# The opening of a gated linear attention layer in another order: loads, low rank, gates and values

## The chip, the cores and the metric

One core of a Trainium2 chip. TensorE (PE) multiplies and writes to PSUM, eight banks of 128 x 512 words; VectorE (DVE) and ScalarE (ACT) read PSUM and the on-chip memory (SBUF) and write either; GpSimd (POOL) works on SBUF; SyncE (SP), ACT and POOL issue DMAs. Each engine has its own instruction list and takes it in order; engines wait for one another by semaphores. The metric is the device time of one execution in microseconds.

## What is computed

A decoder block over x of 2 x 1024 rows of 256: gated linear attention, cross attention over selected context rows, then an attention and mixture-of-experts layer, each followed by a layer norm. The change lies in the first part. The reference for it, cut:

```python
q = (x @ Wq); k = (x @ Wk); v = (x @ Wv)                  # 16 heads; q, k: 8 wide, v: 16 wide
gk = jax.nn.log_sigmoid(x @ Wgk1 @ Wgk2 + bgk2) / 16.0    # Wgk1 is 256 x 16, the low rank
h = h * jnp.exp(gk)[..., None] + kt[..., None] * vt[..., None, :]   # scan over 1024 steps
ot = jnp.einsum('bhk,bhkv->bhv', qt * scale, h)
g = x @ Wg;  o = rmsnorm(o) * gnw * (g * sigmoid(g));  out = o @ Wo
```

The indices (2 x 1024 x 64 whole numbers) select the context rows of the cross attention; they are wrapped and clamped to 0..63 and turned in the opening, too.

## The kernel before

Everything of this stage is one block in `front`. The layout is channels on partitions and time on the free axis, so that one DVE scan instruction (L495) runs 1024 steps for 128 key channels at once. The scan is done once per value channel j (16) and batch (2): 32 rounds `jj`, each of `product` (L490: value rows times k), `state` (L495, the scan) and `output` (L500: times q). `values` on PE (L301) spreads one value row over the key channels with a selection matrix `sel`, from the value products' two parts `vparts`; `turned_values(n)` (L287) makes those for eight j at a time, `parts_hi` and `parts_lo` (L483) split them.

Products are made in three passes of FP32R: weights and rows are each split into a high part (ACT copies, rounding) and a low part (DVE subtracts): `Wlp`, `Wqp`, `Wkp`, `Wvp`, `Wgp` for the weights, `XTp` for the turned rows. `T0` and `T1` name PE's transposes of the first two blocks of 512 rows (L112), `low` the product with Wgk1, `lowT` its copy in SBUF (under the name `c_L` in the trace), `gate` the product with Wgk2 (L268, FP32). On ACT, `gate`, `gate_exp`, `gate_ln` and `gate_decay` make the decay from it: z with its bias, |z|, exp(-|z|), ln(1 + that); DVE's `log_sigmoid` (L480) makes min(z, 0) minus that logarithm, the step called `u`, and ACT exp(u/16).

The order of all engines is written out by hand: each engine's list is the text of its function, and steps are numbered on one semaphore per engine (`S` for PE, `A` for ACT, `V` for DVE), so that a wait for a step is a wait for all steps before it. On PE the opening is T0, T1, low, the first half of q, gate, k, value products, the second half of q, the transposes of the indices, `values` 0 and 1, and then round by round. ACT issues the loads of the weights (L580 to L584), five of which count on one semaphore `s_w`, and its first copy waits for all five. SP issues the blocks of x and both index loads (`load_indices`); behind each index load it waits until that has landed. POOL makes constants and loads the weights of later parts.

## Time and profile before

| | us |
|---|---|
| median of 3 runs | 1491.06 (1490.15 to 1491.69) |
| profiled execution, its own time | 1497.14 |
| its span | 1495.4 |
| PE, DVE, ACT, POOL busy | 1370.9, 961.5, 640.1, 119.0 |

Rows of a timeline give the start in the span, the length and, in brackets, how long the engine sat idle before it and what ended that. Consecutive instructions of a line are merged into one row with their count, so a row's length divided by its count is the cost of one only where they follow one another closely.

### The profile page before, as it was taken

The page shows a single profiled execution, that of the slowest core. Times are in us where ns is not written, and L with a number is a line of the kernel's source. Part 1 is how long each engine was busy: PE and PEld are TensorE (multiplying, and loading weights), DVE is VectorE, ACT ScalarE, POOL GpSimd, SP SyncE. Part 2 cuts the span into 40 slices and gives each one's busy share as a digit, 9 for nine tenths or more (in the row PEclk, how much of TensorE's full clock was granted, in tenths as well). Part 3 has the DMA queues.
Part 4 walks back from the last instruction along what each step waited for, and adds up shares of the span by engine and source line. Part 5 has one row for each costly group of instructions (what it writes and reads, how often), then busy time and mean ns, then how long its engine had stood idle before and what let it go on. Part 6 is the DMA issues. An engine that isn't in the chain of part 4 may idle for free.

```text
span 1495.4 us, 21622 instructions
## 1 busy us (share of the span) xinstructions
PE 1370.9 (92%) x8950; PEld 1076.4 (72%) x8950; DVE 961.5 (64%) x1455; ACT 640.1 (43%) x919; POOL 119.0 (8%) x180
## 2 busy tenths in 40 slices
PE   7786658998879999998899999999999999999997
PEld 5363436666655555555689898999999999999996
DVE  5999966686777777863566664554554545555455
ACT  4577563234336766766432342332322322223232
POOL 4000020000403322321000000000000000000000
PEclk9998878999879999998799999999999999999999
DMA  4000001001432111111200000110000100000001
GB/s 128 1 1 1 0 0 33 0 1 61 147 114 53 44 44 54 49 46 29 84 3 1 1 1 1 57 38 20 28 29 1 57 1 29 29 1 29 0 15 43
DMA packets 35985, 47.62 MB, mean 32 GB/s; under 512 B 8360, under 2 KB 23184, under 8 KB 35888
## 3 DMA queue, kind: packets, MB, share of 16 engines
q1 hardware_dynamic: 33392, 43.70, 9.8%
q0 software_dynamic: 960, 1.73, 0.4%
q8 instruction: 71, 1.16, 0.3%
q10 hardware_dynamic: 1536, 0.81, 0.2%
q14 instruction: 26, 0.21, 0.0%
HBM read 35.47 MB, written 10.49 MB: 31 GB/s over the span
## 4 chain that ended last, share of the span: by engine, by line
PE 49%; DVE 2%; DMA 0%; issue 0%; ACT 0%; DVEq 0%
PE PS L2279 24%; PE PS L2266 23%; PE PS L120 1%; PE PS L2091 1%; PE PS L112 0%; PE PS L2057 0%; PE PS L2079 0%; DVE X L2377 0%; DVE r_st L2137 0%; DVE r_on L2154 0%; DVE r_on L2134 0%; DMA x_b1r<-L_ffn_e_b 0%; DVE X L2141 0%; PE PS L2085 0%; DVE x_mid L2371 0%
## 5 line engine op out<-in xcount | busy, mean ns | idle before, releaser
L2279 PEld LDWEIGHTS PS<-x_w,x_mid 128*128 128x128 f32 x3072 | 402.6, 191 | 21.0
L2279 PE MATMUL PS<-x_w,x_mid 128*128 128x256 f32 x3072 | 408.6, 283 | 0.0
L2266 PE MATMUL PS<-x_h,x_w 128*128 128x512 f32 x1536 | 403.5, 398 | 0.3 <-ACT x_b L2324 0.3
L2322 ACT ACTIVATE x_g<-PS,x_b 128x512 f32<-128x512 f32 x256 | 176.6, 690 | 505.7 <-PE PS L2266 505.4
L2266 PEld LDWEIGHTS PS<-x_h,x_w 128*128 128x128 f32 x1536 | 275.0, 191 | 48.0 <-issue 1.3
L2369 DVE CAST x_mid<-x_g 128x512 fp32r<-128x512 f32 x256 | 109.0, 426 | 305.1 <-ACT x_g L2322 304.5
L1918 DVE TENSOR_REDUCE a_M<-PS 128x2 f32<-128x1024 f32 (+1 forms) x144 | 171.9, 1222 | 64.4 <-PE PS L1678 32.9
L2371 DVE TENSOR_TENSOR x_mid<-x_g,x_mid 128x512 fp32r<-128x512 f32 x256 | 177.2, 692 | 8.8
L1876 ACT ACTIVATE f_parts<-PS 128x512 f32<-128x512 f32 x256 | 142.8, 599 | 77.8 <-PE PS L1728 42.7
L1750 PE MATMUL PS<-f_parts,aV 128*32 128x256 f32 (+2 forms) x1024 | 84.0, 402 | 0.5
L1728 PE MATMUL PS<-aQ,aK 64*128 64x512 f32 x192 | 78.8, 476 | 4.2 <-ACT f_parts L1876 3.5
L495 DVE TENSOR_TENSOR_SCAN qh<-decay,qh 128x1024 f32<-128x1024 f32 x32 | 73.0, 2280 | 0.0
L1728 PEld LDWEIGHTS PS<-aQ,aK 64*128 64x128 f32 x192 | 32.4, 189 | 55.0 <-issue 29.4
L632 ACT ACTIVATE c_hot<-c_idxT,c_cid 128x1024 bf16<-128x1024 bf16 x65 | 70.1, 1138 | 0.0
L2377 DVE SCALAR_TENSOR_TENSOR X<-PS,w_all,X 128x256 f32<-128x256 f32 x128 | 61.0, 478 | 1.8 <-PE PS L2279 1.6
L1674 PE MATMUL PS<-aK,aQ 64*128 64x128 f32 (+3 forms) x256 | 47.5, 358 | 12.2 <-DVE a_M L1918 6.1
L301 PE MATMUL PS<-vparts,g_sel 128*128 128x512 f32 x128 | 40.7, 446 | 12.8 <-DVE qh L490 12.5
L1663 PE MATMUL PS<-aK,aQ 64*128 64x512 f32 x128 | 51.3, 491 | 0.9 <-DVE a_M L1918 0.9
L1566 POOL TENSOR_SCALAR_AFFINE_SELECT f_parts<-f_parts 128x512 f32<-128x512 f32 x48 | 31.4, 654 | 225.4 <-ACT f_parts L1876 223.6
L2048 DVE TENSOR_TENSOR x_w<-x_raw,x_w 128x1024 fp32r<-128x1024 f32 x32 | 39.2, 1227 | 9.5 <-ACT x_w L2043 9.5
L1674 PEld LDWEIGHTS PS<-aK,aQ 64*128 64x128 f32 x256 | 29.1, 195 | 19.5 <-DVE a_M L1918 7.9
L1750 PEld LDWEIGHTS PS<-f_parts,aV 128*32 128x32 f32 x1024 | 21.0, 110 | 29.0 <-issue 21.8
(337 smaller groups left out, 1635.2 us busy)
## 6 DMA issues: line engine op xcount, KB each, us to landing
x_raw<-L_ffn_e_w SPq DMA_DIRECT2D x32, 512.0 KB, 3.8
qk_parts<-f_parts SPq DMA_DIRECT2D x16, 512.0 KB, 2.8
aK<-qk_parts SPq DMA_DIRECT2D x96, 64.0 KB, 2.6
aQ<-qk_parts SPq DMA_DIRECT2D x96, 64.0 KB, 2.6
X<-x SPq DMA_DIRECT2D x4, 512.0 KB, 5.0
out<-X SPq DMA_DIRECT2D x4, 512.0 KB, 2.9
O<-itok_BxSx SPq DMA_DIRECT2D x2, 256.0 KB, 6.3
c_Kblk<-L_attn_Wv ACTq DMA_DIRECT2D x1, 256.0 KB, 5.7
```

The source lines that it names most:

```text
L495: e.tensor_tensor_scan(qh[:, jj % RQ, :], decay[:, batch(jj // HD)], qh[:, jj % RQ, :], 0.0, ALU.mult, ALU.add).then_inc(s_h, 1)
L632: e.activation(hot[:, n % RS, :], self.idxT[:, :], ACT.Sign, bias=self.cid[:, c:c + 1], scale=2.0).then_inc(s_sg, 1)
L1674: e.matmul(bank[r2][:, c0:c0 + w], Q[q][R, s, tile(t)], K[q][R, s, k0:k0 + w], start=c0 == 0, stop=False)
L1728: last = e.matmul(bank, K[q][R, s, tile(TB * h if kind == "k0" else kind)], Q[q][R, s, q0:q0 + BLK], start=True, stop=True)
L1750: last = e.matmul(PS[32 * j:32 * j + 32, 7, dst:dst + w], Vs[m % 2][:, kt, j, :], x, start=k in (0, 3) and half == 0, stop=k in (2, NQD - ...
L1876: e.activation(buf[k][:, j, :], PS[:, 4 + b % 3, :], ACT.Exp).then_inc(A.sem, 1)
L1918: e.tensor_reduce(dst, src, AX.X, ALU.max, negate=True).then_inc(VC.sem, 1)
L2266: last = e.matmul(PS[:, f % 2, :], w1[n % 2][u][:, kt, f * P:(f + 1) * P], self.rows(v, k)[:, kt, :], start=m == 0 and kt == 0, stop=m == ...
L2279: last = e.matmul(out, mid[u][:, f % RM, t * P:(t + 1) * P], w2[n % 2][v][:, f, :], start=f == 0 and m == 0 and t % 2 == 0, stop=f == NF - ...
L2322: e.activation(g[s % RG][:, :], PS[:, f % 2, :], ACT.Gelu, bias=b1[:, n, f:f + 1]).then_inc(A.sem, 1)
L2369: e.tensor_copy(mid[0][:, f % RM, :], g[s % RG][:, :]).then_inc(V.sem, 1)
L2371: e.tensor_tensor(mid[1][:, f % RM, :], g[s % RG][:, :], mid[0][:, f % RM, :].bitcast(F32), ALU.subtract).then_inc(V.sem, 1)
```

## The change

It touches `front`, `load_indices` and nothing behind them.

- *Loads:* ACT issues Wgk1, Wv, Wgk2, bgk2, Wk, Wq, Wg in this order, each with its own semaphore or one for two; each user waits for its own. SP does not wait behind the index loads any more.
- *Unread products:* PE multiplies the identity by itself ten times into a PSUM bank that nobody reads, as soon as the identity is made.
- *Low rank:* its copy to SBUF goes to ACT, in two halves of 512 columns, each released by its own half of the products.
- *Gates from PSUM:* in the first batch ACT takes the absolute value with its bias straight from PSUM; DVE makes min(z + bias, 0) from PSUM and later subtracts the logarithm from that.
- *Values between:* one half of the value products stands ahead of the gate product and one behind; `values(0)` stands ahead of q, which is done in one piece.

The core of the diff:

```diff
@@ PE
+                e.wait_ge(C.sem, C.at("ident"))
+                for _ in range(10):
+                    e.matmul(PS[:, 7, 0:P], ident[:, :], ident[:, :], start=True, stop=True)
...
-                e.wait_ge(V.sem, V.at("w"))
+                e.wait_ge(V.sem, V.at("wl"))
                 low(0, 4)
...
+                e.wait_ge(A.sem, A.at("low0b"))
+                e.wait_ge(s_gk, 16 * 2)
                 gate(4)
...
-                e.wait_ge(A.sem, A.at("z0"))
+                e.wait_ge(V.sem, V.at("zmin0"))
@@ DVE
+                    if i == 0:
+                        e.tensor_tensor(z[:, :], z[:, :], decay[:, batch(0)], ALU.subtract).then_inc(V.sem, 1)
+                        return
...
-                e.wait_ge(S.sem, S.at("low0"))
-                e.tensor_copy(lowT, PS[0:LOW, 4:6, :].rearrange("p b n -> p (b n)")).then_inc(V.sem, 1)
...
+                e.wait_ge(A.sem, A.at("abs0"))
+                e.tensor_scalar(z[:, :], wide(4), bgk2[:, 0:1], 0.0, ALU.add, ALU.min).then_inc(V.sem, 1)
@@ ACT
+                    if i == 0:
+                        e.wait_ge(s_gk, 16 * 2)
+                        e.activation(decay[:, batch(0)], wide(b0), ACT.Abs, bias=bgk2[:, 0:1]).then_inc(A.sem, 1)
+                        return
...
+                def low_copy(half):
+                    cols = slice(half * BLK, (half + 1) * BLK)
+                    e.wait_ge(S.sem, S.at(f"low0{'ab'[half]}"))
+                    e.activation(lowT[:, cols], PS[0:LOW, 4 + half, :], ACT.Copy).then_inc(A.sem, 1)
...
+                low_copy(0)
+                e.wait_ge(s_wqk, 16 * 2)
+                e.activation(Wkp[0][:, :, :], Wk, ACT.Copy)
+                e.activation(Wqp[0][:, :, :], Wq, ACT.Copy).then_inc(A.sem, 1)
+                low_copy(1)
@@ load_indices (SP)
             e.dma_start(idx[:, :, b, :], a["itok_BxSx64_0_2047"][b].rearrange("(t p) k -> p t k", p=P)).then_inc(s_i, 16)
-            e.wait_ge(s_i, 16 * (b + 1))
```

PE's list before, from the low rank's products to the first value rows (`g_...` and `gs_...` are the semaphores waited for):

```order
L259 MATMUL PS<-XTp,Wqp 128x512 x6
L268 MATMUL PS<-c_L,Wgk 128x512 [waits g_dve]
L268 MATMUL PS<-c_L,Wgk 128x512
L259 MATMUL PS<-XTp,Wkp 128x512 x12
L287 MATMUL PS<-XTp,Wvp 128x512 [waits g_dve]
L287 MATMUL PS<-XTp,Wvp 128x512 x11
L259 MATMUL PS<-XTp,Wqp 128x512 x6
L350 MATMUL PS<-ident,O 128x128 [waits g_act,g_dve]
L350 MATMUL PS<-ident,O 128x128 x7
L301 MATMUL PS<-vparts,g_sel 128x512 [waits gs_lo,cs_pool]
L301 MATMUL PS<-vparts,g_sel 128x512 x3
```

and now:

```order
L288 MATMUL PS<-XTp,Wvp 128x512 [waits g_dve]
L288 MATMUL PS<-XTp,Wvp 128x512 x5
L269 MATMUL PS<-c_L,Wgk 128x512 [waits g_gk,g_act]
L269 MATMUL PS<-c_L,Wgk 128x512
L288 MATMUL PS<-XTp,Wvp 128x512 x6
L259 MATMUL PS<-XTp,Wkp 128x512 [waits g_dve]
L259 MATMUL PS<-XTp,Wkp 128x512 x11
L303 MATMUL PS<-vparts,g_sel 128x512 [waits gs_lo,cs_pool]
L303 MATMUL PS<-vparts,g_sel 128x512 x3
L259 MATMUL PS<-XTp,Wqp 128x512 x12
L359 MATMUL PS<-ident,O 128x128 [waits g_dve]
L359 MATMUL PS<-ident,O 128x128 x7
```

The q products (`Wqp`) went from two places, beside the copy of the low rank and behind the value products, to one place behind the first `values` (L303); half of the value products came ahead of the gate product.

DVE's list before, from the low part of Wg to the first scan (V, O and the index input share buffers by name):

```order
L474 TENSOR_TENSOR Wgp<-c_Kblk,Wgp 128x512 [waits g_act]
L519 TENSOR_SCALAR V<-O 128x1024 [waits c_i]
L521 TENSOR_TENSOR O<-V,O 128x1024 [waits g_dve]
L523 TENSOR_SCALAR O<-O 128x1024 [waits g_dve]
L525 COPY KT<-PS 128x1024 [waits g_pe]
L527 CAST vparts<-PS 128x1024 [waits gs_vt]
L483 TENSOR_TENSOR vparts<-PS,vparts 128x1024 [waits gs_hi]
L480 SCALAR_TENSOR_TENSOR z<-z,decay 128x1024 [waits g_act]
L490 TENSOR_TENSOR qh<-PS,KT 128x1024 [waits gs_v,g_dve]
L495 SCALAR_TENSOR_TENSOR qh<-decay,qh 128x1024 [waits g_act,gs_kv]
```

and now:

```order
L527 TENSOR_SCALAR V<-O 128x1024 [waits c_i]
L529 TENSOR_TENSOR O<-V,O 128x1024 [waits g_dve]
L531 TENSOR_SCALAR O<-O 128x1024 [waits g_dve]
L482 TENSOR_TENSOR Wgp<-c_Kblk,Wgp 128x512 [waits g_act]
L535 TENSOR_SCALAR z<-PS,bgk 128x1024 [waits g_act]
L537 CAST vparts<-PS 128x1024 [waits gs_vt]
L494 TENSOR_TENSOR vparts<-PS,vparts 128x1024 [waits gs_hi]
L489 TENSOR_TENSOR z<-z,decay 128x1024 [waits g_act]
L541 COPY KT<-PS 128x1024 [waits g_pe]
L501 TENSOR_TENSOR qh<-PS,KT 128x1024 [waits gs_v,g_dve]
L506 SCALAR_TENSOR_TENSOR qh<-decay,qh 128x1024 [waits g_act,gs_kv]
```

The three index operations (L527 to L531) and Wg stand ahead of a new operation on `z` from PSUM, and the copy of k went from ahead of the value parts to behind `u` (L489).

## Rows read from the trace of the kernel before

**Rows 1.** The page's first line.

```profile
span 1495.4 us, 21622 instructions
```

**Rows 2.** Busy us (instructions) by stretch: PE, PEld, DVE, ACT, POOL, then clock, DMA.

```profile
31.00:80.00 49.00, 38.18 (x220) 23.62 (x221) 48.62 (x34) 29.93 (x30) 0.00 (x0) 0.97 0.00 1
...
120.00:160.00 40.00, 25.49 (x121) 15.65 (x122) 37.21 (x37) 24.92 (x30) 0.00 (x0) 0.82 0.00 0
```

**Rows 3.** Timeline of VectorE (DVE): start us, us, engine, line, operation.

```profile
10.90 2.35 DVE L477 TENSOR_TENSOR XTp<-PS,XTp 128x1024 fp32r<-128x1024 f32 x2
...
18.60 0.67 DVE L474 TENSOR_TENSOR Wgp<-c_Kblk,Wgp 128x512 fp32r<-128x512 f32 x1
...
19.21 0.70 DVE L519 TENSOR_SCALAR V<-O 128x1024 f32<-128x1024 int32 x1
...
21.20 0.69 DVE L523 TENSOR_SCALAR O<-O 128x1024 f32<-128x1024 f32 x1
...
30.98 2.29 DVE L495 TENSOR_TENSOR_SCAN qh<-decay,qh 128x1024 f32<-128x1024 f32 x1
...
40.34 1.22 DVE L483 TENSOR_TENSOR vparts<-PS,vparts 128x1024 fp32r<-128x1024 f32 x1 [0.38 <-ACT vparts L617]
```

**Rows 4.** Timeline of TensorE (PE), 5 to 40 us.

```profile
5.11 1.94 PE L112 MATMUL PS<-ident,X 128*128 128x128 f32 x8 [5.11 <-DMA X<-x]
...
7.28 1.88 PE L112 MATMUL PS<-ident,X 128*128 128x128 f32 x8 [0.23 <-DMA X<-x]
...
12.27 4.49 PE L259 MATMUL PS<-XTp,Wlp 128*16 128x512 f32 x12 [3.11 <-DVE XTp L477]
...
18.08 1.98 PE L268 MATMUL PS<-c_L,Wgk 16*128 16x512 f32 x4
...
27.00 1.04 PE L350 MATMUL PS<-ident,O 128*128 128x128 f32 x8
...
31.56 3.08 PE L278 MATMUL PS<-Wgp,XTp 128*128 128x256 f32 x24 [1.03 <-ACT QT L609]
...
34.48 2.02 PE L301 MATMUL PS<-vparts,g_sel 128*128 128x512 f32 x8
...
36.34 2.91 PE L287 MATMUL PS<-XTp,Wvp 128*128 128x512 f32 x12
```

**Rows 5.** Timeline of ScalarE (ACT), 9 to 26 us.

```profile
9.12 0.23 ACT L635 ACTIVATE Wlp<-c_Kblk 128x32 fp32r<-128x32 f32 x1 [2.84 <-DMA bgk<-L_attn_bgk]
...
9.86 1.92 ACT L590 ACTIVATE XTp<-PS 128x1024 fp32r<-128x1024 f32 x2
...
20.10 1.12 ACT L595 ACTIVATE z<-PS,bgk 128x1024 f32<-128x1024 f32 x1 [7.19 <-PE PS L268]
...
23.43 1.28 ACT L603 ACT_TABLE_LOAD   x1
24.72 1.06 ACT L603 ACTIVATE decay<-decay 128x1024 f32<-128x1024 f32 x1
```

**Rows 6.** DMA queues, 5 to 6 us: packets, MB, share (q1 SP, q10 ACT).

```profile
q1 hardware_dynamic: 238, 0.24, 74.1%
q10 hardware_dynamic: 216, 0.11, 37.6%
```

**Rows 7.** Timeline from 186 to 194 us, PE and DVE.

```profile
186.01 3.64 PE L308 MATMUL PS<-qh,headsum 128*32 128x512 f32 x16 [6.36 <-ACT X L802]
...
189.79 1.22 DVE L490 TENSOR_TENSOR qh<-PS,KT 128x1024 f32<-128x1024 f32 x1 [2.18 <-PE PS L308]
...
193.40 0.61 PE L446 MATMUL PS<-decay 128*128 128x128 f32 x4
```

**Rows 8.** Timeline of SyncE's (SP's) DMA issues, 1 to 16 us.

```profile
1.86 7.36 SPq L833 DMA_DIRECT2D O<-itok_BxSx  x2
...
14.58 0.92 SPq L230 DMA_DIRECT2D X<-x  x2
```

**Rows 9.** DMA queues from 10 to 11 us; q0 is POOL's.

```profile
q0 software_dynamic: 117, 0.36, 107.3%
```

More of the change, by code:

```diff
@@ L264, in low @@
                         last = project(Wlp, half, PS[0:LOW, b0 + half, :])
-                    last.then_inc(S.sem, 1)
+                        if half or not i:
+                            last.then_inc(S.sem, 1)
                 def gate(b0):
@@ L281, in output_gates, with turned_values @@
                     last.then_inc(S.sem, 1)
-                def turned_values(n):
+                def turned_values(n, halves=range(2)):
                     g = n % 2
-                    for half in range(2):
+                    for half in halves:
                         for m, (u, v) in enumerate(PASSES):
@@ L288, in turned_values @@
                                                 start=m == 0 and kt == 0, stop=m == 2 and kt == KD - 1)
-                    last.then_inc(s_vt, 1)
+                    if 1 in halves:
+                        last.then_inc(s_vt, 1)
                 def values(jj):
@@ L337, in _ @@
                     self.transposes(e, X, k, (2 * k, 2 * k + 1)).then_inc(S.sem, 1)
-                e.wait_ge(V.sem, V.at("w"))
+                e.wait_ge(V.sem, V.at("wl"))
                 low(0, 4)
-                project(Wqp, 0, PS[:, 6, :])
-                e.wait_ge(V.sem, V.at("low0"))
+                e.wait_ge(V.sem, V.at("wv"))
+                turned_values(0, (0,))
+                e.wait_ge(A.sem, A.at("low0b"))
+                e.wait_ge(s_gk, 16 * 2)
                 gate(4)
+                turned_values(0, (1,))
+                e.wait_ge(V.sem, V.at("wqk"))
                 both(Wkp, 2)
-                e.wait_ge(V.sem, V.at("wv"))
-                turned_values(0)
-                project(Wqp, 1, PS[:, 7, :]).then_inc(S.sem, 1)
+                values(0)
+                both(Wqp, 6)
                 e.wait_ge(V.sem, V.at("clamp"))
-                e.wait_ge(A.sem, A.at("z0"))
+                e.wait_ge(V.sem, V.at("zmin0"))
                 for t in range(T // P):
@@ L351, in _ @@
                 last.then_inc(S.sem, 1)
-                values(0)
                 values(1)
@@ L515, in _ @@
                 last.then_inc(V.sem, 1)
-                e.wait_ge(A.sem, A.at("wg"))
-                weights_lo(Wg, Wgp).then_inc(V.sem, 1)
+                e.wait_ge(A.sem, A.at("wqk"))
+                weights_lo(Wk, Wkp)
+                weights_lo(Wq, Wqp).then_inc(V.sem, 1)
                 e.wait_ge(self.s_i, 16 * B)
@@ L529, in _ @@
                 log_sigmoid(0)
+                e.wait_ge(S.sem, S.at("k0"))
+                e.tensor_copy(KT[:, batch(0)], wide(2)).then_inc(V.sem, 1)
                 e.wait_ge(V.sem, V.at("k0"))
@@ L578, in _ @@
             def _(e):
-                for t, w in ((Wl, "Wgk1"), (Wq, "Wq"), (Wk, "Wk")):
-                    e.dma_start(t, a["L0_attn_" + w].rearrange("(k p) n -> p k n", p=P)).then_inc(s_w, 16)
-                e.dma_start(Wgk2[:, :], a["L0_attn_Wgk2"]).then_inc(s_w, 16)
-                e.dma_start(bgk2[:, :], a["L0_attn_bgk2"].rearrange("(p o) -> p o", o=1)).then_inc(s_w, 16)
-                e.dma_start(Wv, a["L0_attn_Wv"].rearrange("(k p) n -> p k n", p=P)).then_inc(s_wv, 16)
-                e.dma_start(Wg, a["L0_attn_Wg"].rearrange("(k p) n -> p k n", p=P)).then_inc(s_wg, 16)
+                load = lambda t, w, sem: e.dma_start(t, a["L0_attn_" + w].rearrange("(k p) n -> p k n", p=P)).then_inc(sem, 16)
+                load(Wl, "Wgk1", s_wl)
+                load(Wv, "Wv", s_wv)
+                e.dma_start(Wgk2[:, :], a["L0_attn_Wgk2"]).then_inc(s_gk, 16)
+                e.dma_start(bgk2[:, :], a["L0_attn_bgk2"].rearrange("(p o) -> p o", o=1)).then_inc(s_gk, 16)
+                load(Wk, "Wk", s_wqk)
+                load(Wq, "Wq", s_wqk)
+                load(Wg, "Wg", s_wg)
                 e.sem_inc(A.sem, 1)
@@ L632, in signs @@
                         e.activation(hot[:, n % RS, :], self.idxT[:, :], ACT.Sign, bias=self.cid[:, c:c + 1], scale=2.0).then_inc(s_sg, 1)
-                e.wait_ge(s_w, 16 * 5)
-                for w, parts in ((Wl, Wlp), (Wq, Wqp), (Wk, Wkp)):
-                    last = e.activation(parts[0][:, :, :], w, ACT.Copy)
-                last.then_inc(A.sem, 1)
+                def low_copy(half):
+                    cols = slice(half * BLK, (half + 1) * BLK)
+                    e.wait_ge(S.sem, S.at(f"low0{'ab'[half]}"))
+                    e.activation(lowT[:, cols], PS[0:LOW, 4 + half, :], ACT.Copy).then_inc(A.sem, 1)
+                e.wait_ge(s_wl, 16)
+                e.activation(Wlp[0][:, :, :], Wl, ACT.Copy).then_inc(A.sem, 1)
                 x_hi(0, 0)
```

21 lines of the change are left out of this document (9 added, 12 removed).

## The prediction

> **What bounds the kernel now.** I read the views in this order: the page's first lines for the span, the busy time by stretch, and then the timeline of the first 42 us, engine by engine. The profiled execution has a span of 1495.4 us [rows 1] and took 1497.14 us; the median of the runs is 1491.06 us. The change touches only the opening, so the question is by how much everything behind it moves up, and I subtract that shift from the median. A measurement of this kernel tells about 0.2% (3 us) from no change.
>
> From 31 to 80 us DVE is busy for 48.62 of 49 us [rows 2]. It is one line of scan, product and output per value channel, 32 times, which begins with the first scan at 30.98 us [rows 3]. The one hole in it is 0.38 us ahead of the second group's value parts at 40.34 us [rows 3]; from there to 80 us DVE never waits. So there are two anchors: the first scan (30.98) and that subtraction (40.34). What counts for the end is the later of them: all that follows hangs on it, since loads, signs and sums are released by these same steps.
>
> In front of 30.98 the path is this. ACT sits idle 2.84 us until bgk has landed and copies three weights at 9.12, though the transposes of the first rows were through at 7.05 [rows 4, 5]. It turns to them at 9.86, DVE subtracts, PE starts the low rank's products at 12.27 and needs 4.49 us for 12 of them [rows 3 to 5]. Then come the copy, the gate product at 18.08, z at 20.10, DVE's work on the indices and the value parts, and the scan.
>
> **The change part by part**, in times of the profile.
>
> *Loads waited for by need.* The copy of Wgk1 alone is a small piece of ACT's work, done before the first transposes end. ACT no longer stands in front of them. The value weights go second on ACT's queue. Their rows are 1 KB where those of Wq are 512 B, while X's second block is still in transit: from 5 to 6 us the two queues move 238 and 216 packets [rows 6], nearly one for one. With equal packets X's share falls from two thirds to a half. It moves 0.24 MB in that microsecond; I let its second block land 0.5 us later, at 7.8 instead of 7.28, with 0 and 1 us as bounds. The DMA page of the Trainium skill (DMA: Bandwidth & Descriptors, section Queues, rings and completion order) says that an engine goes round robin between its queue rows, packet by packet. These rows agree; by the page the delay stays, and with shares by bytes it would be 0.
>
> *Unread products while rows load.* Ten FP32 products of the identity can start at about 1.7 us. The nearest row has two such products in 0.61 us at full rate [rows 7], so ten are 3.1 us, or 6.1 at half rate. They end between 4.8 and 7.8. The transposes now run at the slow level: eight take 1.94 us, against 1.04 for eight at 27 us [rows 4]. (The granted clock shown there is 1.00, but the durations are nearly those of the 1.2 GHz level; I go by the durations.) I take an end of 6.1, since the clock should rise under them. Then T0 is 6.1 to 7.1, as before, and T1 7.8 to 8.8, against 9.16 before. The products themselves are read by nobody; their price is what they delay, 0 to 2.8 us.
>
> *Rows to the low rank.* T1 8.8, high part by 9.9, low part by 11.1 (1.92 and 2.35 us for two each, [rows 3, 5]). Its first half is ready at 9.5 (8.2 + one subtraction), the second half's six products start at 11.1 and end at 12.5, at 2.91 / 12 = 0.24 us each (the second value products at 36.34, [rows 4]). Before it was 12.27 + 4.49 = 16.8.
>
> *Copies by halves.* They go from DVE to ACT; a half is half of the 1024 columns that ACT moves in 0.96 us (two in 1.92, [rows 5]), so 0.5 to 0.6 us. The first lies beside the second half's products, and six value products lie beside the second copy (12.6 to 13.2). ACT's copies of Wk and Wq stand between, but are through by then. The six end at 13.95, so PE does not wait for the copy. If that cover were gone, 0.7 us would show. The gate product takes 1.98 us [rows 4], to 15.95.
>
> *Gates from PSUM.* Before: bias into z (1.12 us), then the absolute value of z. Now the absolute value is taken straight from PSUM, and DVE takes bias and minimum from PSUM itself. ACT: 16.0 to 17.1, exp 1.06, table load 1.28, ln 1.06 [rows 5], so 20.5. That saves one operation of ACT's and adds one of about 1.22 us to DVE.
>
> *The indices.* The wait between SP's two index loads goes, so blocks 2 and 3 of the rows queue behind the second one from about 8 us, not from 14.58 [rows 8]. DVE's three operations on the indices and the low part of Wg run from 19.21 to 21.89, plus 0.67: 3.35 us [rows 3]. They now stand ahead of the minimum, so everything of DVE's depends on that landing. Bounds of it: 10.5, if it follows the first as closely as that follows X's second block (the first is in by 9.22, when SP has issued the second, [rows 8]); DVE would then be free of weights only at 13.1. And 14.6 as now: from 10 to 11 us POOL's loads alone keep all engines busy [rows 9], in packets of 3 KB on the mean against 256 B of an index row. I take 13.8, nearer the landing as it was, because all queues have the same bytes to move before it. 13.8 + 3.35 = 17.15 us for the minimum, which is when ACT releases it too (17.1).
>
> *Values between.* DVE then has minimum, high part, low part: 3 x 1.22 [rows 3], to 20.8. Behind them follow u (ln was ready at 20.5), the copy of k and the first product, 3 x 1.2 more, so the first scan starts at 24.4: **6.6 us earlier**.
>
> PE, however, is released at 20.8 by the low part and then has a longer list ahead of the second value group: values(0) 0.93, q 2.91, eight transposes 1.04, values(1) 0.93, output gates 2.92, values(2) and (3) 1.86, the second value products 2.91 [rows 4]. That is 13.5 us, to 34.35. ACT's high part follows, and DVE's subtraction 1.09 us after PE ended, as it does now (36.34 + 2.91 = 39.25, 40.34, [rows 3, 4]). So the second anchor comes at 35.45: **4.9 us earlier**. DVE would have arrived there 8.98 us after the first scan, at 33.4, and waits 2.0 us instead of 0.38. The q products, whose first half was done in the shade of the copy before, now lie all on PE's path; that is where 1.7 us of the first shift stay.
>
> Sum: 1491.06 - 4.9 = **1486.2 us** (profiled: 1492.2).
>
> **The rivals.**
> (a) *The first scan's shift is kept.* PE's list is shorter than my sum (spacings below the durations that I used) or indices are early. Then 6.6: 1484.5. For it: 12 products are spaced less than they last. Against: the hole of 0.38 us shows that PE and ACT are already the later ones there.
> (b) *Half rate in the low rank's products.* PE has a hole between T1's end (8.8) and 9.5; if the clock falls or never rose, the 12 products need 4.49 us as now, not 2.9, and the gate twice 1.98 at worst. That gives 1.6 to 3.5 us back: gain 3.3 to 1.4, 1487.8 to 1489.7. Speaks for it: in the present trace these products ran slow right after 16 transposes [rows 4]. Against: the hole is 0.7 us now, and was 3.11. The TensorE page (Trainium skill, TensorE: Matmul & The Clock Gate, Part 4) says that transposes don't count as activity for the clock gate. By it the clock would fall between the unread products and 9.5 us, which is this rival's time. The trace neither confirms nor excludes it, since a long idle stretch lies between.
> (c) *The unread products or the loads cost what they were to save.* They end at 7.8 at half rate, T0 and T1 run on to 11.6 instead of 8.8, and the gain is 4.9 - 2.8 = 2.1: 1489.0. In this case the change does not do what it says. Indices at 14.6 alone take 0.8 off: 1487.0.
> (d) *Slower.* The place is the stage from 120 us on, where PE runs and rests in turn: mean clock 0.82 from 120 to 160 us [rows 2]. A group of head sums at half rate takes 3.64 us, and DVE then waits 2.18 for it [rows 7]. A program shifted by 5 us may meet such stretches in other places. Three more of them at 2.18 us eat 6.5 us, more than the gain: that is the point from which it decides, and seven give 15.3 - 4.9 = 10.4 us slower, 1501.5. Against: the three runs before lie within 1.5 us, so the pattern is either stable or costs little on average.
>
> **How the numbers follow.** Forecast with all of its small bounds (X 0 to 1 us, indices 10.5 to 14.6, spacings) 0.50; (a) 0.14; (b) 0.14; (c) 0.12; (d) and losses of its kind 0.10, half of them by over 0.2%. Range: (a) reaches 1484.5, and with early indices 1483.5; (b) and (c) reach 1489.7. I take 1483.5 to 1489.5, which leaves out most of (d) and the ends of (a) and (b). Faster by over 0.2% means a gain above 3.0: the forecast, (a), more than half of (b), some of (c): 0.75. Within 0.2%: the rest of (b) and (c), half of (d): 0.20. Slower by over 0.2%: 0.05.
>
> **What would show it.** In the profile of the changed kernel: T0 at about 6.1 with 1.04 us for eight; low products from 9.5 at 0.24 us spacing, ended at 12.5; the gate product at 13.95; minimum at 17.2, released by the indices or ACT; first scan at 24.4; a wait of about 2 us of DVE's ahead of the second value parts at 35.4, and after that the same rows as before, 4.9 us earlier (the head sums of 186.01 at 181.1). I am wrong if the low products last 4 us, if the index operations start after 14.6, or if the second anchor's shift is there and the end's is not.

## The result, and the profile after

| | before | after |
|---|---|---|
| median, run side by side (6 runs each) | 1491.38 us | 1486.41 us |
| profiled execution, its own time | 1497.14 us | 1486.53 us |
| its span | 1495.4 us | 1484.8 us |
| last scan starts at | 200.21 us | 195.73 us |

The ratio of the medians is 0.9964, with a 95% interval of 0.9952 to 0.9976. The medians differ by 4.97 us, and the interval runs from 3.6 to 7.2 us. The forecast was 4.9 us and 1486.2. It is faster by more than the 0.2% that can be told from no change.

The two profiled spans differ by 10.6 us, twice as much as the medians. The last scan accounts for 4.5 us of that. The other 6.1 lie behind it, in code that the change does not touch, and most of them are the profiled execution of before, which took 5.8 us more than its own median. Read the first 200 us of two profiles against each other, and not their spans.

The page's first line of the kernel after, which answers to [rows 1]:

```profile
span 1484.8 us, 21664 instructions
```

Busy time by stretch of the kernel after, columns as in [rows 2]. The second row is the stretch with the lowered clock, which shows 0.76 where it was 0.82; nothing came of it for DVE, with 37.47 us busy instead of 37.21.

```profile
31.00:80.00 49.00, 38.65 (x210) 23.36 (x209) 46.96 (x33) 31.00 (x31) 0.00 (x0) 0.97 0.00 1
...
120.00:160.00 40.00, 26.28 (x128) 14.80 (x120) 37.47 (x38) 24.33 (x28) 0.00 (x0) 0.76 0.00 0
```

Timeline of the kernel after, 0 to 46 us, all engines. It answers to [rows 3 to 5] and [rows 8].

```profile
1.73 4.63 PE L339 MATMUL PS<-ident 128*128 128x128 f32 x20 [1.73 <-POOL ident L240]
...
6.16 2.61 PE L112 MATMUL PS<-ident,X 128*128 128x128 f32 x16
...
7.64 0.92 SPq L230 DMA_DIRECT2D X<-x  x2
...
7.93 1.94 ACT L604 ACTIVATE XTp<-PS 128x1024 fp32r<-128x1024 f32 x2 [1.30 <-PE PS L112]
...
8.99 2.36 DVE L485 TENSOR_TENSOR XTp<-PS,XTp 128x1024 fp32r<-128x1024 f32 x2 [2.13 <-ACT XTp L604]
...
10.36 2.94 PE L259 MATMUL PS<-XTp,Wlp 128*16 128x512 f32 x12 [1.59 <-DVE XTp L485]
...
11.95 0.59 ACT L653 ACTIVATE c_L<-PS 16x512 f32<-16x512 f32 x1 [1.47 <-PE PS L259]
...
13.14 1.54 PE L288 MATMUL PS<-XTp,Wvp 128*128 128x512 f32 x6
...
13.83 1.16 POOL L877 TENSOR_SCALAR_AFFINE_SELECT c_selaug<-c_selaug 128x1024 fp32r<-128x1024 f32 x1
...
13.88 1.66 DVE L527 TENSOR_SCALAR V<-O 128x1024 f32<-128x1024 int32 x1
...
14.62 1.98 PE L269 MATMUL PS<-c_L,Wgk 16*128 16x512 f32 x4
...
16.64 1.12 ACT L609 ACTIVATE decay<-PS,bgk 128x1024 f32<-128x1024 f32 x1 [2.18 <-PE PS L269]
...
18.05 1.28 DVE L535 TENSOR_SCALAR z<-PS,bgk 128x1024 f32<-128x1024 f32 x1
...
20.49 1.23 DVE L494 TENSOR_TENSOR vparts<-PS,vparts 128x1024 fp32r<-128x1024 f32 x1
...
21.86 1.17 PE L303 MATMUL PS<-vparts,g_sel 128*128 128x512 f32 x4 [0.89 <-DVE vparts L494]
...
25.27 2.29 DVE L506 TENSOR_TENSOR_SCAN qh<-decay,qh 128x1024 f32<-128x1024 f32 x1
...
32.14 2.93 PE L288 MATMUL PS<-XTp,Wvp 128*128 128x512 f32 x12
...
35.10 1.03 ACT L634 ACTIVATE vparts<-PS 128x1024 fp32r<-128x1024 f32 x1 [2.56 <-PE PS L288]
...
36.16 1.23 DVE L494 TENSOR_TENSOR vparts<-PS,vparts 128x1024 fp32r<-128x1024 f32 x1 [1.71 <-ACT vparts L634]
```

Follow it from the top. The unread products end at 6.36 and X's first block has landed by then, but 16 transposes still take 2.61 us, where twice 1.04 was forecast. The low rank's products run in one piece from 10.36, at full rate, and take 2.94 us instead of 4.49 [rows 4]. The gate product is at 14.62 instead of 18.08. DVE's operation on z starts at 18.05; it needs ACT's absolute value, which ends at 17.76 (16.64 + 1.12), and its own index operations, which end last. The first scan is at 25.27 instead of 30.98 [rows 3]: 5.7 us earlier. PE, released by the low part of 20.49, works without a hole through to the second value products, which end at 35.07; ACT splits them, and DVE waits 1.71 us for that at 36.16. This second anchor was at 40.34 with a wait of 0.38 [rows 3]: 4.2 us earlier. The shift of the scans, one by one from the two timelines, is 5.7 and 5.5 us for the first two, 4.2 for the next nineteen and 4.5 for the last eleven.

Timeline of the kernel after, 178 to 207 us:

```profile
181.53 3.64 PE L310 MATMUL PS<-qh,headsum 128*32 128x512 f32 x16 [6.36 <-ACT X L826]
...
185.31 1.22 DVE L501 TENSOR_TENSOR qh<-PS,KT 128x1024 f32<-128x1024 f32 x1 [2.18 <-PE PS L310]
...
195.73 2.28 DVE L506 TENSOR_TENSOR_SCAN qh<-decay,qh 128x1024 f32<-128x1024 f32 x1
```

These are the rows of [rows 7], 4.48 us earlier, with the same 3.64 and 2.18 us. The 0.3 us that came on top of 4.2 are a wait of DVE's for ACT at 137.75, 2.21 us long where it was 2.46.

### The profile page after: what moved, and what is told of

Read it like the earlier page. It is cut to its first block, busy times and chain, and to the rows that moved or that the text cites. A ratio compares the mean times of both kernels' runs of the same rounds, so it can differ in the third digit from the quotient of the medians.

```text
span 1484.8 us, 21664 instructions
## 1 busy us (share of the span) xinstructions
PE 1367.8 (92%) x8970; PEld 1077.0 (73%) x8970; DVE 962.4 (65%) x1455; ACT 640.3 (43%) x920; POOL 119.6 (8%) x180
## 3 DMA queue, kind: packets, MB, share of 16 engines
q8 instruction: 71, 1.16, 0.3%
## 4 chain that ended last, share of the span: by engine, by line
PE 50%; DVE 2%; issue 0%; DMA 0%; ACT 0%; DVEq 0%
PE PS L2302 24%; PE PS L2289 23%; PE PS L120 1%; PE PS L2114 1%; PE PS L112 0%; PE PS L2080 0%; PE PS L2102 0%; DVE X L2400 0%; DVE r_st L2160 0%; DVE r_on L2177 0%; DVE r_on L2157 0%; DVE X L2164 0%; PE PS L2108 0%; DMA x_b1r<-L_ffn_e_b 0%; DVE x_mid L2394 0%
## 5 line engine op out<-in xcount | busy, mean ns | idle before, releaser
L303 PE MATMUL PS<-vparts,g_sel 128*128 128x512 f32 x128 | 41.7, 452 | 13.3 <-DVE qh L501 12.4
L303 PEld LDWEIGHTS PS<-vparts,g_sel 128*128 128x128 f32 x128 | 24.3, 207 | 25.0 <-DVE qh L501 16.5
```

## The experiments

The time given first for each variant is its median; "ratio" is against the kernel before on the same chip. There were three series, each on a chip of its own: edits 1 to 4, then the control and edits 6 to 8, then edits 5 and 9 to 11. The kernel before had medians of 1492.27, 1492.59 and 1492.35 us in them. One kernel's runs scatter by 1.5 to 11.5 us within a series. Where a variant moves the stage by one or two microseconds I therefore go by its scans in the timeline, and use the medians only to see whether they contradict it. The theory is the one of the forecast: **the first scan's gain is cut at the second value group by PE's list**. The rivals to it are that the shift is lost elsewhere, or that the unread products or the clock make the result.

**Control.** The changed kernel again, with nothing altered but a blank line.

> The changed kernel once more, as the control beside the three others. Both theories: the low part of the second value group at 36.1 to 36.3 us and the time within 1 us of 1486.4, unless the granted clock falls in other stretches than before, which may move it by 1 to 2 us.

It took 1486.73 us, ratio 0.9963 (0.9949 to 0.9976): the result repeats. Its first scan is at 25.60, the second anchor at 36.51, the last scan at 195.98, each about 0.3 us later. The anchor is thus 0.2 us outside what was expected. The opening itself varies more: PE's list up to the gate product is the same in the eight profiles with ten unread products, and that product starts anywhere from 14.17 (edit 1) to 15.20 (control), 14.62 in the kernel after. A shift of some tenths at one place of one profile therefore proves little; what counts is the time between two events of the same profile.

**1. Half of q's products back in front of the values.**

```diff
                 both(Wkp, 2)
+                project(Wqp, 0, PS[:, 6, :])
                 values(0)
-                both(Wqp, 6)
+                project(Wqp, 1, PS[:, 7, :]).then_inc(S.sem, 1)
```

> The changed kernel with the first half of the q products (six) put back ahead of the first value rows, into PE's hole of 0.89 us there. Theory 1 (the second value group's subtraction is the anchor): first scan unchanged at 25.27 us, that subtraction 0.7 to 1.0 us earlier than 36.16, and the same off the time. Theory 2 (the first scan is the anchor): the subtraction may move, the time does not.

1485.10 us, ratio 0.9959 (0.9945 to 0.9973). From its timeline:

```profile
20.01 1.23 DVE L495 TENSOR_TENSOR vparts<-PS,vparts 128x1024 fp32r<-128x1024 f32 x1
...
24.80 2.29 DVE L507 TENSOR_TENSOR_SCAN qh<-decay,qh 128x1024 f32<-128x1024 f32 x1
...
34.59 1.23 DVE L495 TENSOR_TENSOR vparts<-PS,vparts 128x1024 fp32r<-128x1024 f32 x1 [0.80 <-ACT vparts L635]
```

The second anchor comes 1.57 us earlier, where 0.7 to 1.0 was expected, but 0.5 of that is the opening of this profile: the first low part is at 20.01 instead of 20.49 and the first scan at 24.80 instead of 25.27. From the low part to the anchor it is 14.58 us instead of 15.67, so the edit itself gives 1.1 us. Half of q's products lasts 1.47 us (2.94 / 2); the rest of it, 0.4, still delays the first values, since it does not fit whole into the hole of 0.89 in front of them. DVE's hole shrinks from 1.71 to 0.80, and the last scan is at 194.55, 1.2 us earlier. So it is PE's list between the first low part and the second anchor that holds that anchor, and the shift reaches the end of the stage.

**2. The output gates later**, behind the second value products instead of ahead of them (3 us of PE's list). The same three lines and ACT's `silu(0, 6)` move.

```diff
                 values(1)
-                e.wait_ge(V.sem, V.at("wg"))
-                e.wait_ge(A.sem, A.at("q0"))
-                output_gates(0, 6)
...
                         turned_values(1)
+                        e.wait_ge(V.sem, V.at("wg"))
+                        e.wait_ge(A.sem, A.at("q0"))
+                        output_gates(0, 6)
```

> The changed kernel with the first output gate products (24, 2.9 us) and their silu put behind the second group's value products instead of ahead of them. Theory 1 (anchor is the second group's subtraction, held by PE's list): DVE's hole of 1.71 us goes, the subtraction starts at 34.4 to 34.6 instead of 36.16 us, and 1.7 us come off the time. Theory 2 (first scan is the anchor, or PE's list is taken from by something else): a hole of over 1 us stays, or the shift is lost by the sums of round 4; the time stays within 0.3 us.

1486.52 us, ratio 0.9964 (0.9952 to 0.9977). From its timeline, 30 to 86 us:

```profile
34.46 1.22 DVE L494 TENSOR_TENSOR vparts<-PS,vparts 128x1024 fp32r<-128x1024 f32 x1
...
55.78 4.38 PE L259 MATMUL PS<-XTp,Wlp 128*16 128x512 f32 x12 [1.07 <-DVE XTp L485]
...
79.60 1.23 DVE L491 SCALAR_TENSOR_TENSOR z<-z,decay 128x1024 f32<-128x1024 f32 x1 [1.63 <-ACT decay L620]
```

The hole is gone and the anchor 1.7 us earlier, as the theory says; the first scan (25.37) did not move. But 1.7 us were expected to come off the time, and they did not: 1.2 of them are given back at 79.60, where DVE waits 1.63 us for the second batch's logarithm (0.37 at this place in the kernel after), and the last scan is at 195.24, 0.5 earlier. That chain begins with the second batch's low rank, which took 4.38 us here; in the kernel after it stands at 57.49 and took 2.95. From 55.7 to 58 us the granted clock is 0.50, the level of 1.2 GHz. The moved gates are not shown to be the reason: edit 4, which moves nothing there, has the slow group too (4.25 us), and edit 11, which has this edit in it, has the fast one (2.97). Three of the four profiles of this series have it and none of the other ten, so the chip may have a part in it.

**3. Both, with six unread products.** The edits of 1 and 2, and:

```diff
-                for _ in range(10):
+                for _ in range(6):
```

> Both moves of the two kernels before, and six unread products instead of ten, so that the first transposes can start at 5.1 us when the rows land. Theory 1: DVE has no hole, and the low rank ends 0.5 to 0.9 us earlier if its products keep the full clock: 2.2 to 2.7 us off the changed kernel's time. Theory 2 (ten are needed for the clock): low rank at half rate, over 4 us, and only 0.5 to 1.2 us off.

1485.29 us, ratio 0.996 (0.9945 to 0.9975). The second anchor is at 33.90 without a wait, the last scan at 194.90: of 2.3 us at the anchor 0.8 are left, since the second batch's low rank, at 4.34 us, was slow again. The anchor is where theory 1 puts it; the 2.2 to 2.7 us off the time are not there.

**4. No unread products.**

```diff
-                e.wait_ge(C.sem, C.at("ident"))
-                for _ in range(10):
-                    e.matmul(PS[:, 7, 0:P], ident[:, :], ident[:, :], start=True, stop=True)
```

> The changed kernel without the ten unread products. Theory 1 (they buy the clock): the first transposes start at 5.1 us at the slow level, as before the change, and the low rank's twelve products run at half rate, 4.2 to 4.5 us instead of 2.94; the second value group's low part, at 36.16 us in the changed kernel, comes 1.0 to 1.8 us later, and the time is that much above the changed kernel's. Theory 2 (the transposes alone keep the clock up, since the rows now leave a short hole ahead of the low rank): the low rank runs in 2.9 us, starts about 0.9 us earlier because nothing delays the transposes, and the time is the same or up to 0.8 us less.

1489.86 us (12 runs, 1485.99 to 1493.28), ratio 0.9981 (0.9968 to 0.9995). From its timeline:

```profile
5.24 1.94 PE L112 MATMUL PS<-ident,X 128*128 128x128 f32 x8 [5.24 <-DMA X<-x]
...
7.80 1.97 PE L112 MATMUL PS<-ident,X 128*128 128x128 f32 x8 [0.62 <-DMA X<-x]
...
9.65 4.56 PE L259 MATMUL PS<-XTp,Wlp 128*16 128x512 f32 x12
...
25.92 2.29 DVE L503 TENSOR_TENSOR_SCAN qh<-decay,qh 128x1024 f32<-128x1024 f32 x1
```

The transposes start 0.9 us earlier, but the second group waits for its rows and ends at 9.77, and then the low rank's products take 4.56 us, as before. They end at 14.21 instead of 13.30. The first scan and the second anchor (36.84) are 0.7 us later than in the kernel after, less than the 1.0 to 1.8 expected, and 0.3 later than in the control. At the last scan it is 2.0 us (197.74), mostly by a slow low rank of the second batch (1.48 us of wait at 81.83). The ratios put it at 2.5 us, with overlapping intervals. So the unread products are worth 0.3 to 0.7 us in the opening itself, in one profile; that they do more behind it is not shown.

**5. Twenty unread products.**

```diff
-                for _ in range(10):
+                for _ in range(20):
```

> The changed kernel with twenty unread products instead of ten. Theory 1 (their price is what they delay, one for one): they end at 9.0 to 9.6 us, the first transposes follow, the low rank ends 1.8 to 2.4 us later than 13.3, and both anchors and the time move by as much. Theory 2 (there is slack behind the rows, since the low rank waited for VectorE's subtraction): under 1 us.

1489.92 us (12 runs, 1485.78 to 1497.26), ratio 0.9988 (0.9972 to 1.0004). Timeline:

```profile
1.73 6.28 PE L339 MATMUL PS<-ident 128*128 128x128 f32 x40 [1.73 <-POOL ident L240]
...
7.84 1.91 PE L112 MATMUL PS<-ident,X 128*128 128x128 f32 x16
...
26.00 2.29 DVE L506 TENSOR_TENSOR_SCAN qh<-decay,qh 128x1024 f32<-128x1024 f32 x1
```

Twenty last until 8.01, so both groups of transposes wait for them; they then run at about full rate, and the low rank starts at 11.35 instead of 10.36. It was expected to end 1.8 to 2.4 us later; it ends 1.0 later. The first scan comes at 26.00, 0.7 us later than with ten: 0.3 are absorbed, since the first index operation no longer meets POOL's selection and takes 0.68 us instead of 1.66. This is rival (c)'s mechanism, at a quarter of the price that it was given. Ten looks the better number in the stage; the intervals of the two ratios overlap.

**6. The kernel before with each weight waited for by need, and nothing else**: own semaphores for the weights, and ACT's and DVE's parts of Wq and Wk behind X's.

```diff
-                e.wait_ge(s_w, 16 * 5)
-                for w, parts in ((Wl, Wlp), (Wq, Wqp), (Wk, Wkp)):
+                e.wait_ge(s_wl, 16)
+                e.activation(Wlp[0][:, :, :], Wl, ACT.Copy).then_inc(A.sem, 1)
+                x_hi(0, 0)
+                x_hi(1, 2)
+                e.wait_ge(s_wqk, 16 * 2)
+                for w, parts in ((Wq, Wqp), (Wk, Wkp)):
                     last = e.activation(parts[0][:, :, :], w, ACT.Copy)
                 last.then_inc(A.sem, 1)
-                x_hi(0, 0)
-                x_hi(1, 2)
```

> The kernel before, with one part of the change alone: each weight is waited for where it is used, so that ACT turns to the first transposes without bgk, Wq and Wk (order of the loads, SP's waits and PE's order as before). Theory 1 (the wait at 9.12 us is the start of the path): the low rank's products start at 9.4 to 9.7 instead of 12.27, still at half rate at first, and end 2.2 to 2.8 us earlier; both anchors and the time move by 2.2 to 2.8 us. Theory 2 (the indices, which land at 14.6, or the clock take it back): less than 1.2 us.

1489.27 us (12 runs), ratio 0.9979 (0.9968 to 0.999). Timeline:

```profile
7.56 1.97 PE L112 MATMUL PS<-ident,X 128*128 128x128 f32 x8 [0.23 <-DMA X<-x]
...
9.80 1.55 PE L259 MATMUL PS<-XTp,Wlp 128*16 128x512 f32 x6 [0.27 <-DVE XTp L479]
...
11.91 1.57 PE L259 MATMUL PS<-XTp,Wlp 128*16 128x512 f32 x6 [0.56 <-DVE XTp L479]
...
28.03 2.29 DVE L497 TENSOR_TENSOR_SCAN qh<-decay,qh 128x1024 f32<-128x1024 f32 x1
...
37.40 1.23 DVE L485 TENSOR_TENSOR vparts<-PS,vparts 128x1024 fp32r<-128x1024 f32 x1 [0.38 <-ACT vparts L622]
```

The second anchor comes 2.9 us earlier than in the kernel before (40.34), the last scan 3.1 (197.11). That is two thirds of the whole gain from one part of the change, and a little more than the 2.2 to 2.8 us expected, for a reason that was not: its low rank ran at full rate, though only transposes came before it. Had it run as in edit 4, 4.56 us from 9.80, it would have ended at 14.36 and not at 13.48, and by this estimate 0.9 of the 2.9 us would be missing.

**7. The gates not from PSUM**: z with its bias again, then the absolute value of z on ACT, and DVE's old `log_sigmoid`.

```diff
-                e.wait_ge(A.sem, A.at("abs0"))
-                e.tensor_scalar(z[:, :], wide(4), bgk2[:, 0:1], 0.0, ALU.add, ALU.min).then_inc(V.sem, 1)
```

> The changed kernel with the gates' part undone: ACT adds the bias into z first and then takes the absolute value; VectorE has one operation less ahead of the value parts and takes the minimum with the subtraction. Theory 1 (the anchor is the second value group's low part, held by PE's list, which the first low part releases): that low part of the first group comes 1.0 us earlier and the first scan 0.5 to 0.9 us later (26.0 instead of 25.3), yet the second group's low part comes 0.8 to 1.1 us earlier (35.2) and that comes off the time. Theory 2 (the first scan is the anchor): 0.5 to 0.9 us more time.

1486.68 us, ratio 0.9959 (0.9945 to 0.9973). Timeline:

```profile
22.68 1.23 DVE L488 SCALAR_TENSOR_TENSOR z<-z,decay 128x1024 f32<-128x1024 f32 x1 [1.64 <-ACT decay L614]
...
26.34 2.29 DVE L503 TENSOR_TENSOR_SCAN qh<-decay,qh 128x1024 f32<-128x1024 f32 x1
...
35.52 1.23 DVE L491 TENSOR_TENSOR vparts<-PS,vparts 128x1024 fp32r<-128x1024 f32 x1 [0.19 <-ACT vparts L628]
```

DVE now waits 1.64 us for the logarithm and the first scan is 1.1 us later (26.34 against 25.27, against the control's 25.60 it is 0.7), where 0.5 to 0.9 was expected. But the value parts are 0.7 us earlier, since the operation on z no longer stands in front of them, and so PE's list starts and ends earlier: the second anchor is at 35.52, 0.6 earlier (1.0 against the control), and 0.4 of that (0.6) is left at the last scan (195.35). At the anchor 0.8 to 1.1 was expected. Taken by itself, this part of the change shortens the way that doesn't set the end and lengthens the one that does, by 0.6 to 1.0 us of the 1.28 that the operation on z takes.

**8. POOL's selections later**: those for `c_selaug` and what lies between wait for DVE's last index operation.

```diff
         e.wait_ge(C.sem, C.at("win"))
+        e.wait_ge(self.Vfront.sem, self.Vfront.at("clamp"))
```

> The changed kernel, with POOL's two last large selections (on c_selaug, 1.2 us each) made to wait until VectorE has clamped the indices. Theory 1 (VectorE's index operation of 1.66 us, against 0.70 before the change, was held up by the selection that ran beside it): it and its neighbour take 0.70 and 1.23 us, the minimum on z is released by ACT and starts 0.2 to 0.4 us earlier, and both anchors move by that. Theory 2 (it was the rows' load, which now runs at the same time): 1.66 us stay.

1486.91 us, ratio 0.996 (0.9945 to 0.9974). Timeline:

```profile
12.95 0.69 DVE L527 TENSOR_SCALAR V<-O 128x1024 f32<-128x1024 int32 x1
...
14.21 1.98 PE L269 MATMUL PS<-c_L,Wgk 16*128 16x512 f32 x4
...
17.38 1.28 DVE L535 TENSOR_SCALAR z<-PS,bgk 128x1024 f32<-128x1024 f32 x1 [1.15 <-ACT decay L609]
...
35.51 1.23 DVE L494 TENSOR_TENSOR vparts<-PS,vparts 128x1024 fp32r<-128x1024 f32 x1 [1.72 <-ACT vparts L634]
```

The first index operation, 1.66 us in the kernel after, takes 0.69 us. The operation on z comes at 17.38, now waiting for ACT. The first scan and the second anchor are 0.7 us earlier, where 0.2 to 0.4 was expected. But 0.4 of that is the opening of this profile: the gate product, which no selection touches, is at 14.21 instead of 14.62. By ACT alone z could have started at 17.8 in the kernel after, so the edit is worth 0.3 us there. In edit 10 the gate product is at 14.90 and z at 18.07, and the same move brings nothing. The last scan (193.89) is even 1.8 us earlier, mostly by the second batch's value parts at 85.38, ahead of which DVE waits 0.40 instead of 1.44 us; no run shows why. The median shows nothing of it.

**9. SP waits behind each index load again.**

```diff
             e.dma_start(idx[:, :, b, :], a["itok_BxSx64_0_2047"][b].rearrange("(t p) k -> p t k", p=P)).then_inc(s_i, 16)
+            e.wait_ge(s_i, 16 * (b + 1))
```

> The changed kernel with SP's waits behind both index loads put back. Theory 1: the indices land at 14.4 to 15.0 instead of 10.8 us, their first operation starts then instead of at 13.9 and needs about 0.7 us where it no longer lies beside POOL's selection; the minimum on z starts 0.1 to 0.8 us later, and so do both anchors and the time. Theory 2 (the landing is what VectorE waits for in the changed kernel too): no difference.

1487.24 us (12 runs), ratio 0.9971 (0.996 to 0.9981). Timeline:

```profile
1.73 3.98 PE L339 MATMUL PS<-ident 128*128 128x128 f32 x20 [1.73 <-POOL ident L240]
...
14.82 0.73 DVE L527 TENSOR_SCALAR V<-O 128x1024 f32<-128x1024 int32 x1 [1.20 <-DMA O<-itok_BxSx]
...
18.05 1.28 DVE L535 TENSOR_SCALAR z<-PS,bgk 128x1024 f32<-128x1024 f32 x1
```

DVE now waits 1.20 us for the second index load, which it did not in the kernel after, and z comes at 18.05, to the hundredth as in the kernel after: the operation that waited is short (0.73), the one that didn't is long (1.66). Removing SP's wait bought nothing in this kernel, because it moved the operation to where POOL's selection stands. With the selections moved as well (edit 8) z comes at 17.38, so the two belong together.

**10. Half of q and POOL's selections** (edits 1 and 8 together).

```diff
                 both(Wkp, 2)
+                project(Wqp, 0, PS[:, 6, :])
                 values(0)
...
+        e.wait_ge(self.Vfront.sem, self.Vfront.at("clamp"))
```

> The changed kernel with two moves: the first half of q ahead of the first value rows, and POOL's selections behind the clamp. Theory 1: the second group's low part at 34.3 to 34.9 us instead of 36.2 (hole of 0.8 us left), and 1.3 to 2.0 us off the changed kernel's time, if the granted clock falls in the same places. Theory 2: under 0.5 us.

1487.21 us (12 runs), ratio 0.9962 (0.995 to 0.9973). First scan 25.30, second anchor 35.32, last scan 194.97. The anchor was expected at 34.3 to 34.9. X's second block landed late in its profile (the second transposes at 8.56, the gate product at 14.90), so z waited for ACT and POOL's part brought nothing; from the low part at 20.52 to the anchor it is 14.80 us instead of 15.67, which is q's part again.

**11. All four**: edits 1, 2, 8, and six unread products. The parts are those shown above, with

```diff
-                for _ in range(10):
+                for _ in range(6):
...
                         turned_values(1)
...
+                        output_gates(0, 6)
```

> The changed kernel with four moves more: first half of q ahead of the first value rows, the first output gates behind the second group's value products, six unread products, and POOL's two last large selections behind the clamp of the indices. Theory 1: with no hole of VectorE's ahead of the second group, the first scan's chain is the bound; first scan at 24.3 to 24.8 us, second group's low part at 33.3 to 33.9 instead of 36.2. If the second batch's low rank products (at about 55 us) keep the full clock, 2.3 to 2.9 us come off the changed kernel's time; if they fall to half rate (4.3 us instead of 2.95), 1.0 to 1.5 us. Theory 2 (the moves only shift waits): under 0.5 us.

1486.82 us (12 runs, 1482.98 to 1490.78), ratio 0.9967 (0.9956 to 0.9978). Timeline:

```profile
33.53 1.22 DVE L495 TENSOR_TENSOR vparts<-PS,vparts 128x1024 fp32r<-128x1024 f32 x1
...
54.85 2.97 PE L259 MATMUL PS<-XTp,Wlp 128*16 128x512 f32 x12 [1.07 <-DVE XTp L486]
```

The second anchor is 2.6 us earlier than in the kernel after, the second batch's low rank ran at full rate this time, and all of the 2.6 us are still there at the last scan (193.14). In the stage this is what theory 1 expected. The median is no lower. No variant was shown to beat the changed kernel: the lowest median, 1485.10 of edit 1, lies inside the spread.

Why don't 2.6 us show? The time from the last scan to the end of the span is 1289.0 to 1292.8 us over the thirteen profiles other than that of before, and 1295.2 in that one; code and order are the same in all of them behind the stage. The kernel after has 1289.1, this one 1290.7, edit 1 1292.8 (its profiled execution took 1489.17 us, the slowest of its seven). So what comes behind the stage moves by as much as the stage was shortened, and the granted clock differs there from profile to profile. Here they are in the two profiles of before and after, busy time by stretch:

```profile
200.00:400.00 200.00, 168.22 (x835) 124.51 (x832) 136.28 (x223) 75.56 (x112) 21.87 (x25) 0.90 0.11 35
400.00:600.00 200.00, 183.13 (x1606) 108.69 (x1604) 152.47 (x149) 122.67 (x212) 53.06 (x69) 0.95 0.24 68
```

and of the kernel after:

```profile
200.00:400.00 200.00, 171.79 (x854) 127.90 (x851) 134.86 (x223) 72.53 (x111) 26.47 (x31) 0.91 0.12 37
400.00:600.00 200.00, 183.22 (x1659) 107.64 (x1657) 156.74 (x153) 127.80 (x220) 52.88 (x69) 0.97 0.24 70
```

The granted clock is 0.90 and 0.95 in the first, 0.91 and 0.97 in the second. Edit 1, with 1292.8 us behind the stage, also has 0.95 from 400 to 600 us, and edit 11, with 1290.7, has 0.97. The single executions point the same way: in edit 5 the fastest (1485.78 us) has a mean granted clock of 0.962, the slowest (1497.26) one of 0.952. In edit 6 the order is hardly there: 1490.68 us goes with 0.962, 1487.58 with 0.959. So the clock goes with a part of the scatter at least; no run fixed it to show that it is the cause.

## Why the prediction held, and where its steps missed

The total is right (4.97 us measured, 4.9 forecast; that they are so close is luck, as the end of this section shows), and the cut at the second anchor that it stands on is there, with its hole of 1.71 us (2.0 forecast) and its list of 13.2 us on PE, 21.86 to 35.07 (13.5 forecast). The shift of the first scan, 5.7 us, is cut to 4.2 there, so rival (a) did not happen. Edits 1 and 2 shorten the list and move the anchor; edit 2 leaves the first scan where it was. The steps inside were less good, and their errors partly offset.

- *Transposes.* The forecast let the clock rise under the unread products, so that T0 would last from 6.1 to 7.1. The unread products took 4.63 us, near the 4.4 forecast, but the 16 transposes behind them took 2.61, not 2.08: the high part, released by the first eight, began at 7.93, where their end was forecast at 7.1. This step failed: the eight of T0 are not at the full rate behind the unread products. That varies from one execution to the next: in other profiles with ten unread products T0 took from 1.04 us (edits 8 and 9) to 1.82 (control). The end of the low rank is 13.3, not 12.5.
- *X's second block.* Forecast to land 0.5 us later than 7.28, at most 1. In this profile it was not waited for. Where it was, with the changed order of loads, the second transposes began between 7.58 and 8.56 (8.51 in the control), so 0.3 to 1.3 later. The bound was too narrow.
- *Low rank's products.* Forecast at 0.24 us each; 2.94 / 12 = 0.245. Rival (b) did not happen in the kernel after. Its duration was right where it did (4.56 us, 4.49 forecast, edit 4). The 1.6 to 3.5 us that it was to cost are not there: without the unread products the low rank also starts 0.7 us earlier, and the anchor is only 0.3 to 0.7 us later. The Trainium skill (TensorE: Matmul & The Clock Gate, Part 4) says that a transpose doesn't count as PE being busy in the way of other products. Edit 4 agrees with that, with 4.56 us behind 16 transposes, and edit 6 does not, with 1.55 us for six.
- *Copies by halves.* 0.59 us each, forecast 0.5 to 0.6; the second beside six value products, as it should. The gate product came 0.67 late (14.62, forecast 13.95), from the transposes.
- *Indices.* The landing was forecast at 13.8. DVE came to them at 13.88 and did not wait, so they were in before that. In edit 11 DVE came at 12.54 and did not wait either, so 13.8 was too late by over a microsecond there, without effect on the time. The cost came from where nothing was looked for: the first index operation took 1.66 us instead of 0.70, beside POOL's selection of 13.83, and z's operation was at 18.05 instead of 17.15. Of these 0.9 us the late gate product would have taken 0.6 by itself, since ACT's absolute value ended at 17.76 and not at 17.1; POOL's selection adds 0.3.
- *Values between.* Low part ends at 21.72, forecast 20.8; first scan at 25.27, forecast 24.4. Both 0.9 late, which is what z was. The first shift was 5.7 instead of 6.6, the second 4.2 instead of 4.9.
- *The end.* 0.3 us came back at 137.75 and about half a microsecond behind the stage, which brings 4.2 to 4.97. The latter is inside the measurement's spread. So the forecast had 0.7 us too much at the second anchor, and met the median because as much came on top behind it. That is luck; the steps of the forecast give no reason for it.
- *Rival (d)*, the lowered clock in other places: the waits from 120 to 200 us are the same within 0.25 us. A group that falls to the lower level does cost that much, though: edits 2, 3 and 4 lost 1.1 to 1.3 us each at 79 to 82 us. That it depends on where the work was shifted to is not shown (edit 2).
- *Which part brought the gain:* waiting for weights by need gives 2.9 us of the 4.2 at the second anchor alone, or about 2.0 by the estimate for a slow low rank. Undone alone, the unread products are worth 0.3 to 0.7, SP's wait nothing, and the gates from PSUM minus 0.6 to 1.0. These don't add up to the whole: the first is the part tried alone and the others are parts taken away, and the rate of the low rank is in the first and in the second. What the halves and the values between bring was not tried apart. The forecast entered the gates as a saving of ACT's and one more operation of DVE's; it did not see that the second anchor, on which its own sum rests, pays for the one and has nothing of the other.

## What to carry to other kernels

When a stage is entered earlier, look for the second place at which its engines meet, and sum up the list of the engine that arrives there last, from the event that releases it. An operation that is moved ahead of that event costs time there, even where it shortens another way (0.6 to 1.0 us here, of 1.28). Split a joint wait into waits by need first: here that alone brought about two thirds of the gain. And when code behind a stage runs at a changing clock, judge an edit of one or two microseconds by where the stage ends in the trace, and take off what its opening gained or lost before the edit can act.

## What the runs showed of the hardware

**DVE and POOL wait for one another on SBUF.** An integer to float conversion of 128 x 1024 took 0.70 us before [rows 3] and 0.69 with POOL's selections moved away, but 1.66 us when it began 0.05 us behind a selection of 1.16 us (13.83 to 14.99). If it is held until the selection ends, it ends at 14.99 + 0.70 = 15.69; it ended at 15.54. In edit 6 the next index operation, of two operands, took 2.06 us instead of 1.23 and ended at 18.69; POOL's selection beside it, begun at 13.86, ended at 17.63, and 17.63 + 1.23 = 18.86. There POOL waited too: that selection took 3.77 us instead of 1.16, while three rows of DVE's, on weights and indices in SBUF, ran beside it unslowed (0.74, 0.67 and 0.67 us). Operations on PSUM were not slowed: that on z in edit 8 kept 1.28 us with a selection beside it. The Trainium skill (SBUF — State Buffer, section Who interferes with whom) says that DVE's second port pair is shared with GpSimd and is an exclusive lock. The runs agree: 0.96 us of the 1.16 were waited.

**The clock's rise is not decided by the program alone.** Edits 9 and 10 ran on the same chip and give PE the same work at the start. Ten unread products took 3.98 us in the one and 4.63 in the other, and the eight transposes behind them 1.04 and 1.71. The second batch's low rank, at 57.49 in the kernel after and at 58.18 in edit 4, has the same list in front of it, with the same rests, down to the last of 1.06 and 1.07 us. It takes 2.95 us in the one and 4.25 in the other, and the granted clock is 1.00 and, up to 61 us, 0.50. These two were not run in one series. In the opening, edit 4 and edit 6 both have 16 transposes and then the low rank. In edit 4 the first nine or so products are 0.43 us apart and the last ones 0.23, in edit 6 the first six, from 9.80, take 1.55 us together. The profile gives a granted clock of 1.00 for both stretches, so here the durations have to be read. PE rested 0.62 us between its two groups of transposes in the one and 0.23 in the other, and the chips differ; no run varied either alone. With six or more unread products ahead, twelve products took 2.92 to 3.27 us, or twice 1.55 to 1.57 in halves, in all eleven profiles, at or near the full rate.
